# A routed expert feed-forward on one core: gate and up with the weights held in the matrix engine, the biases per partition

**Trace summary.** How to read it: one execution, slowest core, us unless ns; L and a number is a source line. 1 busy time by engine, 2 the same in 40 slices (tenths; PEclk the granted TensorE clock), 3 DMA queues, 4 the chain that set the end, 5 groups by cost and what they waited for, 6 DMA issues and landing times.

```text
span 133.6 us, 2300 instructions
## 1 busy us (share of the span) xinstructions
PE 109.5 (82%) x573; PEld 86.7 (65%) x573; DVE 71.8 (54%) x249; ACT 50.3 (38%) x153; POOL 63.5 (47%) x93
## 2 busy tenths in 40 slices
PE   6989989989899999993999999999999999700000
PEld 6767776886444588871778888888888888300000
DVE  0687489877890021620176666666666666500853
ACT  3328862797404120000245555555555555310000
POOL 3436502599067787720005555556666666660000
PEclk9999999999999999855699999999999999995555
DMA  4999999999999969968821445436554300005984
GB/s 114 264 327 321 331 320 290 260 308 304 316 305 347 365 211 281 355 196 206 253 70 47 130 121 137 123 120 187 157 162 136 85 0 0 0 0 133 361 286 162
DMA packets 32667, 27.03 MB, mean 202 GB/s; under 512 B 2898, under 2 KB 31630, under 8 KB 32655
## 3 DMA queue, kind: packets, MB, share of 16 engines
q1 hardware_dynamic: 29310, 21.62, 57.7%
q0 software_dynamic: 2256, 4.22, 9.6%
q10 hardware_dynamic: 1088, 1.05, 2.4%
HBM read 17.52 MB, written 11.32 MB: 216 GB/s over the span
## 4 chain that ended last, share of the span: by engine, by line
POOL 30%; issue 24%; DMA 18%; DVE 12%; PE 9%; ACT 2%; SPq 2%; POOLq 1%; DVEq 0%; ACTq 0%
POOL results_dram L400 19%; POOL slots_dram L393 8%; DMA xm_t<-results_dram 5%; DMA slots_dram<-rows,slot 4%; DMA xs<-in_x_dram 4%; DMA bias_gu<-in_L_ffn_rb_dram 3%; DVE stats L818 3%; PE bank L670 2%; POOL rstd L357 2%; DMA results_dram<-r_out,slots_in 2%; DVE acc L1087 1%; PE bank L437 1%; PE bank L658 1%; PE bank L521 1%; POOL var_eps L355 1%
## 5 line engine op out<-in xcount | busy, mean ns | idle before, releaser
L400 POOL DMA_INDIRECT results_dram<-r_out,slots_in x31 | 30.5, 985 | 31.3 <-issue 18.3
L670 PE MATMUL bank<-w_gu,slots_t 128*128 x124 | 33.0, 390 | 0.1
L1047 DVE TENSOR_TENSOR biased<-bank,bias_gu 128x256 f32<-128x256 f32 x31 | 13.2, 425 | 19.2 <-PE bank L670 19.2
L670 PEld LDWEIGHTS bank<-w_gu,slots_t 128*128 128x128 f32 x124 | 21.7, 196 | 2.3 <-issue 0.5
L393 POOL DMA_INDIRECT slots_dram<-rows,slot x16 | 15.6, 977 | 8.9 <-issue 4.6
L785 ACT ACTIVATE r_gated<-biased 128x128 f32<-128x128 f32 x31 | 9.6, 310 | 26.1 <-DVE biased L1047 26.1
L680 PE MATMUL bank<-w_d,r_yt 128*128 x62 | 18.6, 381 | 0.9 <-DVE r_yt L1065 0.9
L779 ACT COPY slots_t<-bank 128x256 f32<-128x256 f32 x31 | 11.6, 375 | 15.8 <-PE bank L658 15.7
L658 PE MATMUL bank<-ident,slots_in 128*128 128x128 f32 x62 | 12.4, 287 | 2.1 <-DMA bias_gu<-in_L_ffn_rb_dram 2.1
L680 PEld LDWEIGHTS bank<-w_d,r_yt 128*128 128x128 f32 x62 | 11.6, 190 | 2.9 <-issue 1.4
L1057 DVE SCALAR_TENSOR_TENSOR r_y<-r_gated,slots_in,biased 128x128 f32<-128x128 f32 x31 | 10.9, 352 | 4.3 <-ACT r_gated L785 0.4
(11 more groups left out here) (106 smaller groups left out, 163.9 us busy)
## 6 DMA issues: line engine op xcount, KB each, us to landing
slots_dram<-empty SPq DMA_DIRECT2D x1, 3999.0 KB, 16.4
slots_in<-slots_dram SPq DMA_DIRECT2D x31, 129.0 KB, 2.2
w_gu<-in_L_ffn_rg_dram SPq DMA_DIRECT2D x8, 256.0 KB, 5.8
w_gu<-in_L_ffn_rw_dram SPq DMA_DIRECT2D x8, 256.0 KB, 6.0
w_d<-in_L_ffn_rw_dram SPq DMA_DIRECT2D x4, 512.0 KB, 6.2
bias_gu<-in_L_ffn_rgb_dram SPq DMA_DIRECT2D x2, 512.0 KB, 6.3
bias_gu<-in_L_ffn_rb_dram SPq DMA_DIRECT2D x2, 512.0 KB, 5.5
xm_t<-results_dram SPq DMA_DIRECT2D x4, 256.0 KB, 5.4
```

Source lines behind the costliest of these rows:

```text
L400: pool.indirect_dma_start(out=results_dram[:, :], out_offset=bass.IndirectOffsetOnAxis(ap=slots_in[:, c % SLOT_RING, :].bitcast(U32)[:, D: ...
L670: mm = pe.matmul(bank[2 + c % 2][:, 0:2 * F], slots_t[:, c % 2, k, :], w_gu[:, k, bass.ds(expert[c], 1), :], start=(k == 0), stop=(k == KC ...
L1047: dve.tensor_tensor(biased[:, c % 2, :], bank[2 + c % 2][:, 0:2 * F], bias_gu[:, bass.ds(expert[c], 1), :].rearrange("p o f -> p (o f)"), ...
```

**Old kernel.**

| what | value |
|---|---|
| time, median of 3 runs | 135.57 us (134.49 to 136.26) |
| the profiled execution: own time, span | 135.33 us, 133.6 us |
| busy over the span: PE, PE weight load, DVE, ACT, POOL | 82%, 65%, 54%, 38%, 47% |
| 70 to 110 us (middle of the routed loop): PE busy, granted clock | 100%, 1.00 |
| 63 to 67 us (its first tiles): granted clock | 0.62 |
| 70 to 110 us: busy DVE, ACT, POOL | 66%, 51%, 60% |
| last bias load: issued, landed | 57.41 us, 61.62 us |
| first of the `slots_in` reads issued; first turn of a slot tile | 60.37 us; 62.49 us |
| gate and up (L670), first and last tile begin | 63.70 us, 112.97 us |
| first of the slot scatters (L393) begins; one from the next | 37.46 us; 1.27 us apart |
| read-back of the results begins; span ends | 120.78 us; 133.6 us |

**Reference program.**

```python
# b=8, s=128, d=256, f=128, E=16 routed, SH=2 shared, K=2
def _experts_all(x, g, gb, w1, b1, w2, b2):
    y = gelu(einsum('bsd,edf->bsef', x, g) + gb)           # exact erf
    y = y * (einsum('bsd,edf->bsef', x, w1) + b1)
    return einsum('bsef,efd->bsed', y, w2) + b2
aff = sigmoid(einsum('bsd,de->bse', x, wa))
topk_p, topk_i = top_k(aff, K)
topk_p = topk_p / sum(topk_p)
combine = sum(one_hot(topk_i, E) * topk_p[..., None], axis=2)
routed = einsum('bsed,bse->bsd', _experts_all(x, rg, rgb, rw1, rb1, rw2, rb2), combine)
shared = sum(_experts_all(x, sg, sgb, sw1, sb1, sw2, sb2), axis=2)
return x + shared + routed
```

**Patch.** Gate and up are now two pairs of matmuls. The weights (128 x 128) are what the PE holds, and the 128 slots of `slots_t` are streamed; the product comes out with the features on the partitions, so the biases are one column each: gate's goes into the gelu instruction, up's into VectorE's multiplication, whose result is already `r_yt`. `add_bias`, `turn_y` and `copy_y` are gone, and with them the four broadcast loads of the biases (4 x 512 KB written). `w_gu` is laid out by expert, each with 512 columns of weights and 2 of biases, and VectorE copies the 514 columns of a tile's expert to a ring of three (`w_now`), from which PE, ScalarE and VectorE read at fixed addresses. The biases get into `w_gu` by one more small ScalarE copy of the transposed bias rows. The gate share is now multiplied in when the down product is copied out. Down runs two tiles behind the turning, not three.

```diff
     TILE_NOS = -(-NT // 4) * 4
-    LAST_LAG = 3
+    LAST_LAG = 2
+    WEIGHT_RING = 3
+    GU = 2 * KC * F
     OUT_RING = 8
...
     SENT_TOGETHER = 4
-    ROUTED_LOADS = 5 * E // 4 + 4
+    ROUTED_LOADS = 5 * E // 4
     CONSTS = 6
...
         empty = sb("empty", [P, D + 2])
-        w_gu = sb("w_gu", [P, KC, E, 2 * F])
...
+        w_gu = sb("w_gu", [P, E, GU + 2])
         w_d = sb("w_d", [P, E, D])
-        bias_gu = sb("bias_gu", [P, E, 2 * F])
+        w_now = sb("w_now", [P, WEIGHT_RING, GU + 2])
         slots_in = sb("slots_in", [P, SLOT_RING, D + 2])
         slots_t = sb("slots_t", [P, 2, KC, P])
-        biased = sb("biased", [P, 2, 2 * F])
-        r_gated = sb("r_gated", [P, 2, F])
-        r_y = sb("r_y", [P, 2, F])
+        r_gated = sb("r_gated", [P, 2, P])
         r_yt = sb("r_yt", [P, 2, P])
...
                 for c in range(KC):
-                    sp.dma_start(w_gu[:, c, e:e + 4, 0:F],
-                                 rg[e:e + 4, c * P:(c + 1) * P, :].rearrange("e p f -> p e f")).then_inc(routed_in, 16)
-                    sp.dma_start(w_gu[:, c, e:e + 4, F:2 * F],
-                                 rw1[e:e + 4, c * P:(c + 1) * P, :].rearrange("e p f -> p e f")).then_inc(routed_in, 16)
+                    for half, src in enumerate((rg, rw1)):
+                        o = (half * KC + c) * F
+                        sp.dma_start(w_gu[:, e:e + 4, o:o + F],
+                                     src[e:e + 4, c * P:(c + 1) * P, :].rearrange("e p f -> p e f")
+                                     ).then_inc(routed_in, 16)
                 sp.dma_start(w_d[:, e:e + 4, :], rw2[e:e + 4].rearrange("e f d -> f e d")).then_inc(routed_in, 16)
...
-            for e in range(0, E, E // 2):
-                for half, src in enumerate((rgb, rb1)):
-                    sp.wait_ge(slots_sent[max(0, e // (E // 2) * 2 + half - 1)], 16 * SENT_TOGETHER)
-                    sp.dma_start(bias_gu[:, e:e + E // 2, half * F:(half + 1) * F],
-                                 src[e:e + E // 2].rearrange("(o e) f -> o e f", o=1).broadcast_to([P, E // 2, F])
-                                 ).then_inc(routed_in, 16)
...
-            pe.wait_ge(bias_copied, 1)
+            pe.wait_ge(bias_copied, 2)
             shared_up(0, 0)
...
-            def routed_up(c):
+            def routed_gate(c):
                 pe.wait_ge(slots_copied, c + 1)
+                pe.wait_ge(w_now_made, c + 1)
                 if c < 2:
...
                 else:
-                    pe.wait_ge(r_biased, c - 1)
+                    pe.wait_ge(r_gelu_made, c - 1)
                 for k in range(KC):
-                    mm = pe.matmul(bank[2 + c % 2][:, 0:2 * F], slots_t[:, c % 2, k, :],
-                                   w_gu[:, k, bass.ds(expert[c], 1), :], start=(k == 0), stop=(k == KC - 1))
+                    mm = pe.matmul(bank[2 + c % 2][:, 0:P], w_now[:, c % WEIGHT_RING, k * F:(k + 1) * F],
+                                   slots_t[:, c % 2, k, :], start=(k == 0), stop=(k == KC - 1))
+                mm.then_inc(r_gate_made, 1)
...
+            def routed_up(c):
+                if c >= 2:
+                    pe.wait_ge(r_yt_made, c - 1)
+                for k in range(KC):
+                    mm = pe.matmul(bank[4 + c % 2][:, 0:P], w_now[:, c % WEIGHT_RING, (KC + k) * F:(KC + k + 1) * F],
+                                   slots_t[:, c % 2, k, :], start=(k == 0), stop=(k == KC - 1))
                 mm.then_inc(r_up_made, 1)
...
             def routed_down(c):
-                pe.wait_ge(r_y_copied, c + 1)
+                pe.wait_ge(r_yt_made, c + 1)
                 if c < 2:
...
                           start=True, stop=True).then_inc(r_down_made, 1)
...
-            def turn_y(c):
-                pe.wait_ge(r_y_made, c + 1)
-                if c < 2:
-                    pe.wait_ge(down_added, T)
-                else:
-                    pe.wait_ge(r_y_copied, c - 1)
-                pe.transpose(bank[4 + c % 2][:, 0:P], r_y[:, c % 2, :], ident[:, :]).then_inc(r_y_turned, 1)
...
                 if 1 <= s < NT + 1:
+                    routed_gate(s - 1)
                     routed_up(s - 1)
...
                     routed_down(s - LAST_LAG)
-                if 2 <= s < NT + 2:
-                    turn_y(s - 2)
...
             act.copy(bias_t[:, :], bank[6][:, 0:2 * EA]).then_inc(bias_copied, 1)
+            act.copy(w_gu[:, :, GU:GU + 2],
+                     bank[6][:, 0:2 * EA].rearrange("p (h e) -> p e h", h=2)[:, 0:E, :]).then_inc(bias_copied, 1)
...
             def routed_gelu(c):
-                act.wait_ge(r_biased, c + 1)
+                act.wait_ge(r_gate_made, c + 1)
+                act.wait_ge(w_now_made, c + 1)
                 if c >= 2:
-                    act.wait_ge(r_y_made, c - 1)
-                act.activation(r_gated[:, c % 2, :], biased[:, c % 2, 0:F], ACT.Gelu).then_inc(r_gelu_made, 1)
+                    act.wait_ge(r_yt_made, c - 1)
+                act.activation(r_gated[:, c % 2, :], bank[2 + c % 2][:, 0:P], ACT.Gelu,
+                               bias=w_now[:, c % WEIGHT_RING, GU:GU + 1]).then_inc(r_gelu_made, 1)
...
                 act.wait_ge(r_down_made, c + 1)
+                act.wait_ge(slots_read[c % SLOT_RING], 16 * (c // SLOT_RING + 1))
                 if c >= OUT_RING:
...
                     act.wait_ge(r_out_sent[c % OUT_RING], 16 * (c // OUT_RING))
-                act.copy(r_out[:, c % OUT_RING, :], bank[6 + c % 2][:, 0:D]).then_inc(r_out_copied, 1)
+                act.mul(r_out[:, c % OUT_RING, :], bank[6 + c % 2][:, 0:D],
+                        slots_in[:, c % SLOT_RING, D + 1:D + 2]).then_inc(r_out_copied, 1)
...
-            def add_bias(c):
+            def copy_weights(c):
+                if c >= WEIGHT_RING:
...
+                    dve.wait_ge(r_up_made, c - WEIGHT_RING + 1)
+                    dve.wait_ge(r_gelu_made, c - WEIGHT_RING + 1)
+                    dve.wait_ge(r_yt_made, c - WEIGHT_RING + 1)
+                dve.tensor_copy(w_now[:, c % WEIGHT_RING, :],
+                                w_gu[:, bass.ds(expert[c], 1), :].rearrange("p o m -> p (o m)")
+                                ).then_inc(w_now_made, 1)
...
+            def multiply(c):
                 dve.wait_ge(r_up_made, c + 1)
-                if c >= 2:
-                    dve.wait_ge(r_y_made, c - 1)
-                dve.tensor_tensor(biased[:, c % 2, :], bank[2 + c % 2][:, 0:2 * F],
-                                  bias_gu[:, bass.ds(expert[c], 1), :].rearrange("p o f -> p (o f)"),
-                                  ALU.add).then_inc(r_biased, 1)
...
-            def multiply(c):
-                dve.wait_ge(r_biased, c + 1)
                 dve.wait_ge(r_gelu_made, c + 1)
                 if c >= 2:
-                    dve.wait_ge(r_y_turned, c - 1)
...
-                dve.scalar_tensor_tensor(out=r_y[:, c % 2, :], in0=r_gated[:, c % 2, :],
-                                         scalar=slots_in[:, c % SLOT_RING, D + 1:D + 2], in1=biased[:, c % 2, F:2 * F],
-                                         op0=ALU.mult, op1=ALU.mult).then_inc(r_y_made, 1)
...
-            def copy_y(c):
-                dve.wait_ge(r_y_turned, c + 1)
-                if c >= 2:
                     dve.wait_ge(r_down_made, c - 1)
-                dve.tensor_copy(r_yt[:, c % 2, :], bank[4 + c % 2][:, 0:P]).then_inc(r_y_copied, 1)
+                dve.scalar_tensor_tensor(out=r_yt[:, c % 2, :], in0=bank[4 + c % 2][:, 0:P],
+                                         scalar=w_now[:, c % WEIGHT_RING, GU + 1:GU + 2], in1=r_gated[:, c % 2, :],
+                                         op0=ALU.add, op1=ALU.mult).then_inc(r_yt_made, 1)
...
             expert = experts_of(DVE)
+            dve.wait_ge(bias_copied, 2)
             dve.wait_ge(routed_in, 16 * ROUTED_LOADS)
-            for s in range(NT + LAST_LAG):
-                if 1 <= s < NT + 1:
-                    add_bias(s - 1)
-                if 2 <= s < NT + 2:
-                    copy_y(s - 2)
-                if 1 <= s < NT + 1:
-                    multiply(s - 1)
...
+            copy_weights(0)
+            copy_weights(1)
+            for c in range(NT):
+                multiply(c)
+                if c + 2 < NT:
+                    copy_weights(c + 2)
```

More of the change, by code:

```diff
@@ L234, in xattn_moe @@
         r_up_made = sem("r_up_made")
-        r_biased = sem("r_biased")
+        w_now_made = sem("w_now_made")
+        r_gate_made = sem("r_gate_made")
         r_gelu_made = sem("r_gelu_made")
-        r_y_made = sem("r_y_made")
-        r_y_turned = sem("r_y_turned")
-        r_y_copied = sem("r_y_copied")
+        r_yt_made = sem("r_yt_made")
         r_down_made = sem("r_down_made")
```

**After the run.** The kernel now needs 3.1% less time.

| what | before | after |
|---|---|---|
| time, median | 135.06 us of 4 (134.49 to 136.26) | 131.52 us of 4 (129.63 to 132.59) |
| ratio, 95% interval | 1 | 0.9686 (0.9604 to 0.9768) |
| ratio on a second chip | 1 (136.35 us, median of 7) | 0.9568 (0.9530 to 0.9605), 130.57 us of 4 |
| profiled execution: own time, span | 135.33 us, 133.6 us | 129.63 us, 127.9 us |
| first gate begins | 63.70 us | 61.80 us |

The kernel is faster, by 3 to 4% in the two measurements. The ratio leaves executions of the slower state out, which the median of after does not. A "gate" here is a tile's gate product on PE (in the kernel before, gate and up at once); the "tail" is what lies behind the last of them.

A forecast was written before the change was run, and what follows sets the result against it. PE was taken to bound the loop before and after the change. From 135.6 us, 2.4 (loop), 1.3 (behind the last gate) and 0.6 (start) were subtracted, giving 131.3 us, range 129.2 to 134.6.

The forecast's parts named there:

- the term of the bias loads: Before the loop: slot reads were issued only at 60.37 us, behind the scatters, so removing these loads gives 0.5 to 0.9 us.
- PE sets the period, the others follow: Loop over 31 tiles: PE never idles, 1.62 us a tile; GpSimd, able to keep 1.29 us, follows; new period 1.55 us.
- eight weight loads of 128 columns instead of four make gate and up 0.90 us in place of 0.86: Gate and up on PE: eight instructions, each with its own weight load, at 0.113 us each, become 0.90 us.
- The feared pace of 0.12 us or more: Loop on PE: weight loads after each 128 columns might keep the period at 1.65 to 1.7 us, ending at 136 us.
- 2.4 us over the loop: First gate to last, 30 periods, 49.3 us before: the shorter PE period of 1.55 us saves about 2.4 us.
- some 1.3 us behind the last gate, by the missing turn, its copy and one tile of lag: Last gate (112.97 us) to last scatter (118.52 us): without these three, some 1.3 us less.
- The feared way to the other side: Loop: VectorE's 514-column copies slow GpSimd's descriptor writing, with 0.26 us to spare; period 1.65 to 1.7 us, time 136 us.
- The extra small ScalarE copy: The added small copy on ScalarE may cost 0.1 to 0.2 us.

**Why the prediction was right, and where its terms were off.**

The kernel became faster, 131.52 us measured where 131.3 us was predicted, because PE, which sets the period of the routed loop, lost work: from one tile to the next it takes 1.55 us in place of 1.62, and the 30 periods took 46.86 us in place of 49.27 in the two profiles. The turn of y (the transpose of each tile's product before the down matmul) is the cause of that. With one transpose put back on PE, on data that nobody needs, the period was 1.65 us; with the turn and its copy taken out of the kernel before and nothing else changed, it was 1.52 us and the kernel was 3.9 us faster by the ratio, 3.3 by the medians. The remaining gain lies at the two ends of the loop: 1.5 us behind the last gate, of which 1.3 are the one tile of lag that fell away (down now runs two tiles behind the turning, not three), and 1.2 to 1.7 us ahead of the first gate, from the four broadcast loads of the biases that no longer delay the scatters and the slot reads.

That the median came within 0.2 us of the forecast is partly luck. The parts above add up to 5.1 to 5.6 us where the sum had 4.3, the two profiles are 5.7 us apart, and on a second chip the ratio (0.957) makes 5.9 us; executions of the changed kernel alone range from 129.63 to 132.59 us. The mechanism is what the runs bear out, and the term of the bias loads was too small.

- The step "PE sets the period, the others follow" held. PE is busy all the time from 70 to 110 us in both kernels, and a product added to it lengthened the period by its full 0.11 us.
- The step "eight weight loads of 128 columns instead of four make gate and up 0.90 us in place of 0.86" held: 0.90 us, read from 0.45 us for four instructions. It was sized by an earlier stage of the same kernel with the same form (0.113 us an instruction). "TensorE: Matmul & The Clock Gate" of the Trainium skill, section "LDWEIGHTS (loading the stationary operand)", gives columns / 1.2 in ns, 107 ns for 128 columns; the 0.112 us measured here from one instruction to the next is within 5% of it. That does not show that the loads set the pace: the kernel before took 0.86 us for four instructions of 256 streamed columns, so half as many columns come to 0.107 us by streaming too (an estimate from that row). Shown is that eight instructions of 128 cost 0.03 to 0.04 us a tile more than four of 256. The feared pace of 0.12 us or more did not come about.
- The step "2.4 us over the loop" held: 49.27 - 46.86 = 2.41 us. The rounded periods of the prediction, 1.62 and 1.55, would give only 30 x 0.07 = 2.1 us; the measured ones, 1.625 and 1.546, give 2.4. In a second profile of the changed kernel the loop was only 0.9 us shorter at the same period, because PE ran at a granted clock of 0.50 until 68 us in place of 64. The sum stood on the period; the slow beginning (the first tiles run at that clock) adds 1.5 us of spread to it.
- The step "some 1.3 us behind the last gate, by the missing turn, its copy and one tile of lag" had nearly the right size (1.49 us) by luck, for only the last of its three causes counts. With the turn and the copy alone taken out of the kernel before this stretch stayed at 5.55 us; with the changed kernel's lag set back to three it rose from 4.06 to 5.35 us. What counts there is how many scatters GpSimd has still to issue, at 1.29 us each, not how long the last tile's path through PE and VectorE is.
- The step "the bias loads are worth 0.5 to 0.9 us, since the slot reads are issued only at 60.37, behind the scatters" was sized too low. From the last slot scatter to the first gate the kernel before took 6.98 us and the changed one 5.76; over four profiles with the loads and four without the means are 7.56 and 5.85 us, so 1.2 to 1.7 us. With the loads put back alone it took 7.36 us, and with the loads put back but waited for by nobody 7.88 us. What failed is that the issue of the reads was taken as fixed by GpSimd's pace. It is fixed by the landing of the last scatters, and the loads in flight delay that: from the start of the last scatter to the issue of the reads it was 3.65 us in the kernel before, 3.20 with the unwaited loads and 2.55 in the changed kernel. That is 1.1 of the 1.2 us; from the issue to the first turn the kernel before needed 2.12 us and the changed one 2.09, so the wait for the loads, which the chain of waits names there, cost next to nothing: the last of them had landed at 61.62 us, 0.87 us before the first turn. In other executions the loads delay the slot reads as well (3.57 us to the first turn with nobody waiting for the loads, 2.87 with the loads waited for, against 2.07 to 2.18 in the four profiles without them).
- The feared way to the other side did not come about. VectorE's copy of 514 columns takes 421 ns and in the profile lies wholly within 27 of GpSimd's 31 result scatters, which stayed at 986 ns on average against 985 before. "SBUF — State Buffer" of the Trainium skill, section "SBUF: two separate sides", says that a float32 copy within SBUF brings VectorE into a mode in which GpSimd cannot write its descriptors. No trace here names the mode in which the copy ran; that it took 421 ns for 514 columns, where VectorE's float32 addition within SBUF takes 419 ns for 256, speaks for a faster one. The lengthening that would follow is not there: a scatter that began at 80.74 us and a copy from 80.88 to 81.30 us lie over one another and both have their usual length. In the loop the copy nearly always begins 0.13 to 0.15 us after the scatter, so only this alignment is tested; the one copy that began 0.46 us into a scatter went with a scatter of 1.02 us in place of 0.98. Measured, there is no cost in the loop.
- The extra small ScalarE copy (0.1 to 0.2 us in the sum) cannot be told from the spread of the start: the first slot scatter began at 36.78 and 37.75 us in two profiles of the changed kernel, 37.46 in that of before.

**What to carry to other kernels.**

When one engine is full through a loop, list its instructions from start to start and ask which of them only exists because of the layout of a neighbour; choosing which operand is held so that the result comes out turned saved 0.11 us a tile and cost 0.03, by eight shorter instructions in place of four. Behind the last tile of such a loop, count what the slowest issuer still has in hand: each tile of lag was one scatter, 1.29 us. A load that the chain of waits names may cost by its traffic and not by the wait: with the bias loads put back and nobody waiting for them, the stretch before the first gate was 7.88 us in the one profile taken, as long as with the wait (7.36) and 2 us longer than without the loads (5.8).

**What the runs showed of the hardware.**

- The time at half clock at the start of the loop varies from one execution of a kernel to the next: the changed kernel had a granted clock of 0.50 (the level of 1.2 GHz) from 57.2 to 64.0 us in one profile and from 57.8 to 68.1 us in the other, PE being busy without a pause from the first gate on in both, and needed 46.86 and 48.35 us from the first gate to the last. In both, PE stood idle for 2.9 and 2.6 us waiting for the slots, but the clock had fallen 0.6 and 1.2 us before that idle time, while PE was working through products of zeros; in the kernel before it fell at 55.8 us, during products over 18 rows.
- A copy of 128 x 514 float32 within SBUF took VectorE 420 ns (417 to 432), 0.82 ns a column; its addition of 128 x 256 within SBUF took 419 ns, and its float32 multiplication of 128 x 128 with one operand in PSUM took 351 ns.
- ScalarE's instructions took longer with an operand for each partition: gelu of 128 x 128 took 310 ns without a bias and 368 ns with one (its input then in PSUM), the copy of 128 x 256 from PSUM 355 ns, and with a scale for each partition 474 ns. It had room for it, 67% busy in the loop.
- The slot scatters took 2.5 to 2.6 us at the median from issue to landing in the four profiles without the bias loads and 5.0 to 5.4 us in the four with them (48 to 64 us of the profiles), while GpSimd issued them at the same pace, 19.2 to 19.3 us from the first of the 16 to the last.
